# Every 64th message tile of a graph layer fetched by SyncE, row by row

## The chip, the cores and the metric

One core of one Trainium2 chip. The metric is the device time of one execution, in microseconds (us), as the median of several runs. Engines: PE (TensorE), DVE (VectorE), ACT (ScalarE), POOL (GpSimd) and SyncE (SP), which here only waits and starts transfers.

## The reference, cut to what matters

Four layers of message passing over 6250 nodes of 256 features and 100,000 edges sorted by destination, then an attention layer over 131,072 edges that chooses two of four experts for each node. Only the first part is touched:

```
dst = minimum((6250 * uniform(100000) ** 2).astype(int32), 49999)   # sorted, src with it
h = layernorm(x) @ W_in + b_in
for l in range(4):
    msg = segment_sum((h * dinv)[src], dst) * dinv
    z = relu((h + msg) @ Wl[l] + bl[l] + mean(h) @ Wg[l] + bg[l])
    h = layernorm(z) * gamma[l] + beta[l]
x = x + h                                                           # and then the experts
```

## The kernel before

The nodes are 49 blocks of 128 (NB), NP = 6272 rows. A table in DRAM, gnn_table (6272 x 256 f32, one row of 1 KB for each node), holds the messages of a layer. The sorted edges are cut into TILES = 784 tiles of 128. A tile is fetched by one indirect gather of POOL: 128 table rows, one to each partition, into a slot of `got`, a ring of GOT_RING = 64 slots in SBUF (tile n goes to slot n % 64).

A cell is a tile together with one node block that it has edges for. A tile in which a block ends serves more than one cell, so there are M_GNN = 832 cells for 784 tiles, in 104 chunks of CH = 8. For each cell ACT builds a 128 x 128 selection matrix (`hot`), PE multiplies it with the tile's slot (L1090), and DVE adds the 128 x 256 result to the block's sums (L1157). PE and DVE walk over the chunks in hardware loops and load eight slot numbers (`gnn_slot`) or block numbers (`gnn_block`) into registers for each chunk (`load_values`, L120). `gnn_need` tells PE which turn of gathers a chunk needs.

POOL works in TURNS = 98 turns of eight tiles for each layer; its program is written out, without a loop. At turn q (from the eighth on) it waits until chunk q - 2 has been multiplied (`summed`), because that frees the slots, and until turn q - 4 has landed (`landed`); it then issues eight gathers (L977). SyncE (L956) waits in turn for each turn's gathers and raises `landed`, for which PE waits.

```
for q in range(TURNS):
    r = q % SIGNALS
    sp.wait_ge(gathered[r], (l * signals_of(r) + q // SIGNALS + 1) * (16 * CH))
    sp.sem_inc(landed, 1)
```

At a layer's start SyncE also loads weights and biases of the next layer (L937 to L952; L938 and L939 are the two bias rows of 1 x 256). At its end it stores the new table in seven pieces of 896 KB (L960), and POOL waits for these (`table_in`) before the next layer. In layer 0 POOL issues 49 more gathers behind its last turn (L348), for the attention layer.

Ahead of the layers, `list_cells` stores the sorted edge list to DRAM (L461) and works out on DVE the rows, slots, blocks and needs of all cells (L540 to L632), with POOL gathering list rows (L348) for the degrees meanwhile.

Of the kernel before, what the change touches and what calls it, by code (L numbers as in the profile page):

```python
# [5 lines left out]
F32 = mybir.dt.float32  # L6
# [3 lines left out]
I32 = mybir.dt.int32  # L10
# [40 lines left out]
M_GNN = cells_bound(E_GNN, 2 * CH)  # L51
TILES = M_GNN - (NB - 1)
GOT_RING = 64
REGION = 2 * NB * D + EXPERTS * DC * HID + EXPERTS * HM * D


# [61 lines left out]
def load_values(nc, eng, row, most):  # L118

    return nc.values_load_multi_w_load_instructions(  # L120
        row, engines=(eng.engine,), min_val=0, max_val=most,
        skip_runtime_bounds_check_because="the rows come from block_of_tile: a count of blocks, at most NB - 1 by its min")[1]
# [252 lines left out]
def list_cells(nc, t, region, lists, slots):  # L375
# [4 lines left out]
    with ExitStack() as c:  # L380
# [5 lines left out]
        def take(*shape, d=F32, halves=1):  # L386
            n = math.prod(shape) // halves
            at[0] += n
            assert at[0] <= REGION
            a = region[:, at[0] - n:at[0]]  # L390
            if d != F32:
                a = a.bitcast(d)
            names = "abcd"[:len(shape)]
            return a if len(shape) == 1 else a.rearrange(f"p ({' '.join(names)}) -> p {' '.join(names)}", **dict(zip(names[1:], shape[1:])))
# [11 lines left out]
        idx_h = take(FN * P, d=F16, halves=2)  # L406
        tile_i = take(M, d=I32)
        need_i = take(M // CH, d=I32)
        ident_h = take(P, d=F16, halves=2)
        node_h = take(M, d=F16, halves=2)  # L410
        node_f = take(M)
# [33 lines left out]
             "edge_done", "edge_ready", "rows_ready", "zero_ready", "end_ready", "end_done", "ended_ready", "blocks_done",  # L445
             "own_ready", "cells_done", "sqrt_in", "sqrt_out"))
        edge_near_in = sem("near_in_edge")
        BANK = 512
        pieces = [(h, min(BANK, M - h)) for h in range(0, M, BANK)]
        block_ps = lambda h, w: ps[:, h // BANK, 0:w]  # L450
# [7 lines left out]
        @block.sync  # L458
        def _(sp):
            for l in range(LISTS):  # L460
                sp.dma_start(lists[l].rearrange("(p g) e -> p (g e)", g=FN), t.sorted[:, l, :]).then_inc(list_out, 16)  # L461
            sp.wait_ge(zero_ready, SET + 1)
            for k in range(HEADS):
                sp.dma_start(slots.rearrange("(k p s) h -> k p (s h)", p=P, k=HEADS)[k], zero[:, :]).then_inc(slots_out, 16)
            sp.wait_ge(slots_out, 16 * HEADS)
# [69 lines left out]
        def _(ve):  # L535
# [70 lines left out]
            last.then_inc(own_ready, 1)  # L606
            v.tensor_copy(t.gnn_block[:, 0:M], block_f[0:1, 0:M])
            ch.link(v.tensor_tensor(tile_i[0:1, 0:M], cell_iota[0:1, 0:M], block_f[0:1, 0:M], ALU.subtract))
            v.tensor_scalar(t.gnn_slot[:, :], tile_i[0:1, 0:M], GOT_RING - 1, None, ALU.bitwise_and)
            last_tile = tile_i[0:1, 0:M].rearrange("p (m c) -> p m c", c=CH)[:, :, CH - 1]  # L610
            ch.link(v.tensor_scalar(need_i[0:1, :], last_tile, int(math.log2(CH)), None, ALU.arith_shift_right))
            v.tensor_scalar(t.gnn_need[:, :], need_i[0:1, :], float(SET + 1), None, ALU.add)
# [5 lines left out]
            v.tensor_scalar(t.gnn_idx[:, :], idx_h[:, 0:TILES].bitcast(I16), float(-FIELD_BASE), 0.0, ALU.add, ALU.max)  # L618
            ch.link(v.tensor_scalar(node_f[:, 0:M], node_h[:, 0:M].bitcast(I16), float(-FIELD_BASE), None, ALU.add))
            ch.link(v.scalar_tensor_tensor(t.gnn_node[:, 0:M], block_f[:, 0:M], float(P), node_f[:, 0:M], ALU.mult, ALU.subtract))  # L620
            bounds.vector(ve, ch.link, after, below)
            ch.link(v.tensor_tensor(count[:, :], after[:, :], below[:, :], ALU.subtract))
            v.tensor_scalar(degree[:, :], count[:, :], 1.0, -0.5, ALU.add, ALU.mult)
# [252 lines left out]
def gnn_layers(nc, t, second, gat_list, Wl, bl, Wg, bg, gamma, beta, table):  # L876
# [9 lines left out]
    LEAD = -(-(NB - 1) // CH)  # L886
    SIGNALS = 4
    signals_of = lambda r: len(range(r, TURNS, SIGNALS))
    with ExitStack() as c:
        sb = lambda n, s, d=F32: c.enter_context(nc.sbuf_tensor("g_" + n, s, d))  # L890
        sem = semaphores(nc, c, "g_")
# [9 lines left out]
        bias = sb("bias", [P, D])  # L901
        mean_col = sb("mean_col", [P, DC])
        mean_wide = sb("mean_wide", [P, DC, P])
        got = second[:, 0:GOT_RING * D].rearrange("p (a b) -> p a b", b=D)
        hot = sb("hot", [P, 2, CH, P])
        away = sb("away", [P, 2, CH, P])
        spare_space = second[:, NB * D:]
# [14 lines left out]
        hot_ready, summed, added = (two(n) for n in ("hot_ready", "summed", "added"))  # L922
        gathered = [sem(f"gathered{q}") for q in range(SIGNALS)]
        landed = sem("landed")
        near = sb("near", [P, NB * P])
        bounds = node_bounds(nc, t, c, sem, "g_", gat_list, near, second[:, GOT_RING * D:GOT_RING * D + GRP * P], t.whole_gat[:, :], t.whole_gat_i, ps[:, 1, 0:NB])
        attention_step, bounds_done = sem("attention_step"), sem("bounds_done")
        below, after, some_edges, slot_i, at_end = (sb(n, [P, NB]) for n in ("below", "after", "some_edges", "slot_i", "at_end"))
        nc.all_engine_barrier()
# [4 lines left out]
        @block.sync  # L934
        def _(sp):
            def context_weights(l):
                sp.dma_start(wg[:, :, :], Wg[l].rearrange("(c p) d -> p c d", p=P)).then_inc(ctx_in, 16)  # L937
                sp.dma_start(bias_l[:, :], bl[l:l + 1, :]).then_inc(ctx_in, 16)  # L938
                sp.dma_start(bias_g[:, :], bg[l:l + 1, :]).then_inc(ctx_in, 16)  # L939

            context_weights(0)
            sp.dma_start(gam_col[:, :, :], gamma.rearrange("l (c p) -> p l c", p=P), allow_slow_non_contiguous=True).then_inc(cols_in, 16)
            sp.dma_start(bet_col[:, :, :], beta.rearrange("l (c p) -> p l c", p=P), allow_slow_non_contiguous=True).then_inc(cols_in, 16)
            sp.dma_start(gam[:, :], gamma[LAYERS - 1:LAYERS, :].to_broadcast([P, D])).then_inc(last_in, 16)
            sp.dma_start(bet[:, :], beta[LAYERS - 1:LAYERS, :].to_broadcast([P, D])).then_inc(last_in, 16)
            for l in range(LAYERS):
                if l + 1 < LAYERS:
                    sp.wait_ge(ctx_done, SET + l + 1)
                    context_weights(l + 1)
                    if l > 0:  # L950
                        sp.wait_ge(made, SET + l * NG)
                    sp.dma_start(wl[:, :, :], Wl[l + 1].rearrange("(c p) d -> p c d", p=P)).then_inc(wl_in, 16)  # L952
                for q in range(TURNS):
                    r = q % SIGNALS
                    sp.wait_ge(gathered[r], (l * signals_of(r) + q // SIGNALS + 1) * (16 * CH))
                    sp.sem_inc(landed, 1)  # L956
                if l + 1 < LAYERS:
                    for i in range(NG):
                        sp.wait_ge(table_rows, SET + l * NG + i + 1)
                        sp.dma_start(table_v[:, i * GRP:(i + 1) * GRP, :], rows[:, i % 2, :, :]).then_inc(table_in[i % 2], 16)  # L960

        @block.gpsimd
        def _(gp):
            for l in range(LAYERS):
                if l > 0:
                    for k in range(2):
                        gp.wait_ge(table_in[k], l * (16 * IN_HALF[k]))
                    gp.wait_ge(sums_set, SET + l * NG)
                for q in range(TURNS):
                    if q >= RUNS:  # L970
                        m = q - RUNS + LEAD
                        gp.wait_ge(summed[m % 2], SET + l * IT + m // 2 + 1)
                    if q >= SIGNALS:
                        gp.wait_ge(landed, SET + l * TURNS + q - SIGNALS + 1)
                    for j in range(CH):
                        n = q * CH + j
                        gp.indirect_dma_start(  # L977
                            out=got[:, n % GOT_RING, :], out_offset=None, in_=table,
                            in_offset=bass.IndirectOffsetOnAxis(ap=t.gnn_idx[:, n:n + 1], axis=0)).then_inc(gathered[q % SIGNALS], 16)
                if l == 0:  # L980
                    bounds.gpsimd(gp)
# [85 lines left out]
        def _(pe):  # L1067
# [8 lines left out]
            def sums(l):  # L1076
                pe.wait_ge(bias_ready, SET + l + 1)
                if l > 0:
                    pe.wait_ge(table_rows, SET + l * NG)
                with pe.Fori(0, IT) as i:  # L1080
                    for k in range(2):
                        n = l * IT + i
                        slot = load_values(nc, pe, t.gnn_slot[0:1, bass.ds(i * (2 * CH) + k * CH, CH)], GOT_RING - 1)
                        need = pe.value_load(t.gnn_need[0:1, bass.ds(i * 2 + k, 1)], min_val=SET + 1, max_val=SET + TURNS)
                        pe.wait_ge(hot_ready[k], SET + n + 1)

                        pe.wait_ge(added[k], SET + n)
                        pe.wait_ge(landed, need + l * TURNS)
                        for j in range(CH):
                            last = nc.tensor.matmul(half(4 * k, j), hot[:, k, j, :], got[:, bass.ds(slot[j], 1), :].rearrange("p a b -> p (a b)"),  # L1090
                                                    start=True, stop=True)
                        last.then_inc(summed[k], 1)
# [690 lines left out]
def build(nc, a, out):  # L1783
# [11 lines left out]
    with ExitStack() as c:  # L1795
# [27 lines left out]
        t.msg_space = first  # L1823
        t.yT = first.rearrange("p (a b) -> p a b", b=NP)
        t.h = second[:, 0:NB * D].rearrange("p (a b) -> p a b", b=D)
        g = ExitStack()
        gsb = lambda n, s, d=F32: g.enter_context(nc.sbuf_tensor(n, s, d))
        t.gnn_idx = gsb("gnn_idx", [P, TILES], I32)
# [43 lines left out]
```

## Time and profile before

| | us |
|---|---|
| median of 3 runs | 6515.38 (6514.22 to 6515.44) |
| the profiled execution, its own time | 6519.63 |
| its span, first to last instruction | 6517.8 |
| POOL busy | 4169.6 (64%) |
| PE busy | 3532.3 (54%) |
| DVE busy | 2715.0 (42%) |
| ACT busy | 2015.6 (31%) |

The profile is of one execution. Busy time leaves out instructions of the sequencers: register work, waits, and the issuing of transfers by SyncE. A gather of POOL counts as busy while its descriptors are made. "Idle before" is an engine's idle time ahead of a group of instructions, with what ended it; "issue" means that it waited for nothing that the profile shows. A name like SPq or DVEq is the sequencer of that engine.

### The profile page before, as it was taken

How to read it: one execution, taken by the hardware profiler on the slowest of the kernel's cores; microseconds unless marked ns; L12 is line 12 of the kernel's file. 1: busy time of each engine (PE TensorE's matmuls, PEld its weight loads, DVE VectorE, ACT ScalarE, POOL GpSimd, SP SyncE). 2: the span in 40 equal slices, each digit the busy share in tenths (PEclk: the TensorE clock that was granted, in tenths of full speed). 3: DMA queues.
4: the chain of work that ended last, by engine and by line, in shares of the span. 5: the costliest groups of instructions: out<-in, count | busy, mean ns of one | idle time of the engine just before them, and what ended most of it. 6: DMA issues, size and time to landing. Idle time of an engine off the chain costs nothing. (4 is left out here: it accounts for less than half of the span.)

```text
span 6517.8 us, 60301 instructions
## 1 busy us (share of the span) xinstructions
PE 3532.3 (54%) x11172; PEld 2655.2 (41%) x11173; DVE 2715.0 (42%) x6807; ACT 2015.6 (31%) x4828; POOL 4169.6 (64%) x4384
## 2 busy tenths in 40 slices
PE   5212555556555555555665565555634666666520
PEld 3212444445444444444444454444423444444310
DVE  9893333335433333533333343333355122222226
ACT  6002333334333333433333343333331111111100
POOL 0015777777677777277777637777735777777771
PEclk9555777778777777877777777777766888888755
DMA  1003333333333333233333323333314122222244
GB/s 55 0 26 113 105 105 105 105 105 98 106 105 105 105 105 105 81 105 105 105 105 105 92 91 105 105 105 105 105 56 128 37 42 42 42 42 42 42 109 154
DMA packets 322264, 569.27 MB, mean 87 GB/s; under 512 B 85192, under 2 KB 213616, under 8 KB 322016
## 3 DMA queue, kind: packets, MB, share of 16 engines
q0 software_dynamic: 189632, 431.11, 24.6%
q1 hardware_dynamic: 132512, 136.89, 6.3%
q8 instruction: 35, 0.57, 0.0%
q14 instruction: 85, 0.70, 0.0%
HBM read 487.05 MB, written 80.66 MB: 87 GB/s over the span
## 5 line engine op out<-in xcount | busy, mean ns | idle before, releaser
L977 POOL DMA_INDIRECT region<-gnn_table,gnn_idx x3136 | 2976.3, 949 | 1236.7 <-issue 954.8
L1090 PE MATMUL g_ps<-region,g_hot 128*128 x6656 | 2332.2, 527 | 1623.3 <-SPq L956 1589.3
L1090 PEld LDWEIGHTS g_ps<-region,g_hot 128*128 128x128 f32 x6656 | 1794.7, 276 | 2160.8 <-issue 1778.8
L1157 DVE TENSOR_TENSOR region<-region,g_ps 128x256 f32 x3328 | 1399.5, 421 | 2432.1 <-PE g_ps L1090 1980.1
L988 ACT ACTIVATE g_away<-iota_f,gnn_node 128x128 f32<-128x128 f32 x3328 | 1017.2, 388 | 2469.4 <-PE g_ps L1090 2456.5
L1481 POOL DMA_INDIRECT x_got<-gat_table,gat_idx x1024 | 981.7, 959 | 312.2 <-issue 312.2
L1542 PE MATMUL x_ps<-region 128*128 128x448 f32 x896 | 409.4, 617 | 387.9 <-ACT region L1592 383.0
L994 ACT ACTIVATE g_hot<-g_away 128x1024 f32<-128x1024 f32 x416 | 439.6, 1057 | 13.1
L1542 PEld LDWEIGHTS x_ps<-region 128*128 128x128 f32 x896 | 194.1, 220 | 590.2 <-ACT region L1592 402.7
L1645 DVE TENSOR_TENSOR x_e<-x_got,x_adst 128x128 f32<-128x128 f32 x32 | 9.5, 296 | 957.8 <-DMA x_got<-gat_table,gat_idx 957.8
L1554 PE MATMUL x_ps<-region 128*128 128x256 f32 x1568 | 345.8, 381 | 25.4 <-DVE region L1675 25.4
L1554 PEld LDWEIGHTS x_ps<-region 128*128 128x128 f32 x1568 | 299.8, 191 | 75.7 <-issue 35.8
L469 POOL MEMSET region<- 128x128 f32 x1 | 0.2, 207 | 446.3 <-POOLq L455 446.3
L1596 ACT ACTIVATE x_factor<-x_gap 128x256 f32<-128x256 f32 x32 | 13.3, 416 | 874.7 <-DVE x_gap L1656 874.7
L280 DVE TENSOR_TENSOR region<-region 128x512 f32<-128x512 f32 (+1 forms) x223 | 183.6, 823 | 7.6
L281 DVE TENSOR_TENSOR region<-region 128x512 f32<-128x512 f32 (+1 forms) x223 | 181.8, 815 | 0.0
L1592 ACT ACTIVATE region<-x_ps,x_b 128x896 f32<-128x896 f32 x112 | 109.9, 1006 | 183.8 <-PE x_ps L1542 183.5
L1110 PE MATMUL g_ps<-region 128*128 128x256 f32 x588 | 139.1, 396 | 29.6 <-ACT region L1039 29.6
L1298 POOL DMA_INDIRECT slots<-rows,start_slot x49 | 53.6, 1094 | 137.6 <-DVE rows L1330 123.5
L1110 PEld LDWEIGHTS g_ps<-region 128*128 128x128 f32 x588 | 115.5, 199 | 50.2 <-issue 33.9
L1015 ACT ACTIVATE region<-region,dinv 128x256 f32<-128x256 f32 x196 | 81.1, 503 | 108.6 <-DVE region L1157 75.3
L1150 DVE SCALAR_TENSOR_TENSOR region<-g_bias,root,region 128x256 f32 x196 | 95.1, 485 | 36.5 <-DVE region L1157 35.1
(346 smaller groups left out, 2021.0 us busy)
## 6 DMA issues: line engine op xcount, KB each, us to landing
region<-gnn_table,gnn_idx POOLq DMA_INDIRECT x3136, 2.8
gnn_table<-region SPq DMA_DIRECT2D x28, 896.0 KB, 4.4
y<-region SPq DMA_DIRECT2D x28, 896.0 KB, 4.3
region<-y SPq DMA_DIRECT2D x28, 896.0 KB, 11.4
x_got<-gat_table,gat_idx POOLq DMA_INDIRECT x1024, 2.4
res<-x_run SPq DMA_DIRECT2D x32, 384.0 KB, 2.7
region<-in_x SPq DMA_DIRECT2D x7, 896.0 KB, 10.3
a_xg<-in_x SPq DMA_DIRECT2D x7, 896.0 KB
```

The costliest lines, as they stand in the source:

```text
L280: v.tensor_tensor(pairs(out, stride)[:, :, 0, :], low, high, ALU.min)
L281: return v.tensor_tensor(pairs(out, stride)[:, :, 1, :], low, high, ALU.max)
L977: gp.indirect_dma_start(out=got[:, n % GOT_RING, :], out_offset=None, in_=table, in_offset=bass.IndirectOffsetOnAxis(ap=t.gnn_idx[:, n:n + ...
L988: last = nc.scalar.activation(away[:, k, j, :], t.iota_f[:, :], ACT.Abs, bias=t.gnn_node[:, bass.ds(col + j, 1)])
L994: nc.scalar.activation(hot[:, k, :, :].rearrange("p a b -> p (a b)"), away[:, k, :, :].rearrange("p a b -> p (a b)"), ACT.Relu, scale=-1.0 ...
L1090: last = nc.tensor.matmul(half(4 * k, j), hot[:, k, j, :], got[:, bass.ds(slot[j], 1), :].rearrange("p a b -> p (a b)"), start=True, stop= ...
L1110: last = nc.tensor.matmul(half(4, j), hT[:, i % 2, k, j * P:(j + 1) * P], wl[:, k, :], start=(k == 0), stop=(k == DC - 1))
L1157: ins = v.tensor_tensor(m, m, half(4 * k, j), ALU.add)
L1481: gp.indirect_dma_start(out=got[:, n % RING, j, :], out_offset=None, in_=table, in_offset=bass.IndirectOffsetOnAxis(ap=t.gat_idx[:, n * C ...
L1542: last = nc.tensor.matmul(ps[:, 2 * (m % 2) + f, 0:HALF], w1[:, q, k, m * P:(m + 1) * P], t.yT[:, k, i * TOK + f * HALF:i * TOK + (f + 1) ...
L1554: last = nc.tensor.matmul(y_ps(j), hidden[:, u % 2, m, j * P:(j + 1) * P], w2[:, u % EXPERTS, m, :], start=(m == 0), stop=(m == HM - 1))
L1592: nc.scalar.activation(hidden[:, u % 2, m, :].rearrange("p (a b) -> p a b", a=2), ps[:, 2 * (m % 2):2 * (m % 2) + 2, 0:HALF], ACT.Gelu, bi ...
```

## The change

Of each 64 tiles the last one (n % 64 == 63, ROWWISE = 12 in a layer, while g < 12) is no longer gathered by POOL. SyncE fetches its 128 rows with 128 plain transfers of one row each, 16 in each of the ring's eight turns. The row numbers of these tiles are copied from the sorted list in DRAM to one partition (`row_idx`, 12 x 128 numbers) and cleaned on DVE; SyncE loads eight at a time into registers. `got` has a 65th slot: tile 63 of a ring goes to slot 63 or 64 in turn, and `gnn_slot` is made to say so. Ahead of a ring's rows SyncE waits until the chunk that used the slot two rings ago is multiplied. In the ring's last turn it waits for the rows to land (`rowwise`) before it raises `landed`.

```diff
--- before.py
+++ after.py
@@ -51,6 +51,8 @@
 M_GNN = cells_bound(E_GNN, 2 * CH)
 TILES = M_GNN - (NB - 1)
 GOT_RING = 64
+ROWWISE = TILES // GOT_RING
+ROW_SPACE = (GOT_RING + 1) * D + NB // 7 * P
 REGION = 2 * NB * D + EXPERTS * DC * HID + EXPERTS * HM * D
 
 
@@ -386,7 +388,7 @@
         def take(*shape, d=F32, halves=1):
             n = math.prod(shape) // halves
             at[0] += n
-            assert at[0] <= REGION
+            assert at[0] <= NB * D + ROW_SPACE
             a = region[:, at[0] - n:at[0]]
             if d != F32:
                 a = a.bitcast(d)
@@ -406,6 +408,8 @@
         idx_h = take(FN * P, d=F16, halves=2)
         tile_i = take(M, d=I32)
         need_i = take(M // CH, d=I32)
+        slot_rows = take(2, M, d=I32)
+        slot_row = lambda k: slot_rows[0:1, k, :]
         ident_h = take(P, d=F16, halves=2)
         node_h = take(M, d=F16, halves=2)
         node_f = take(M)
@@ -445,6 +449,7 @@
              "edge_done", "edge_ready", "rows_ready", "zero_ready", "end_ready", "end_done", "ended_ready", "blocks_done",
              "own_ready", "cells_done", "sqrt_in", "sqrt_out"))
         edge_near_in = sem("near_in_edge")
+        rows_listed = sem("rows_in_list")
         BANK = 512
         pieces = [(h, min(BANK, M - h)) for h in range(0, M, BANK)]
         block_ps = lambda h, w: ps[:, h // BANK, 0:w]
@@ -459,6 +464,9 @@
         def _(sp):
             for l in range(LISTS):
                 sp.dma_start(lists[l].rearrange("(p g) e -> p (g e)", g=FN), t.sorted[:, l, :]).then_inc(list_out, 16)
+            sp.wait_ge(list_out, 16 * LISTS)
+            sp.dma_start(t.row_idx[0:1, :].bitcast(F32).rearrange("o (g e) -> o g e", e=P),
+                         lists[0].rearrange("(g r) e -> r g e", r=GOT_RING)[GOT_RING - 1:GOT_RING, 0:ROWWISE, :]).then_inc(rows_listed, 16)
             sp.wait_ge(zero_ready, SET + 1)
             for k in range(HEADS):
                 sp.dma_start(slots.rearrange("(k p s) h -> k p (s h)", p=P, k=HEADS)[k], zero[:, :]).then_inc(slots_out, 16)
@@ -606,7 +614,12 @@
             last.then_inc(own_ready, 1)
             v.tensor_copy(t.gnn_block[:, 0:M], block_f[0:1, 0:M])
             ch.link(v.tensor_tensor(tile_i[0:1, 0:M], cell_iota[0:1, 0:M], block_f[0:1, 0:M], ALU.subtract))
-            v.tensor_scalar(t.gnn_slot[:, :], tile_i[0:1, 0:M], GOT_RING - 1, None, ALU.bitwise_and)
+            turn_i, second_i = slot_row(0), slot_row(1)
+            v.tensor_scalar(turn_i, tile_i[0:1, 0:M], int(math.log2(GOT_RING)), 1, ALU.logical_shift_right, ALU.bitwise_and)
+            ch.link(v.tensor_scalar(t.gnn_slot[:, :], tile_i[0:1, 0:M], GOT_RING - 1, None, ALU.bitwise_and))
+            ch.link(v.tensor_scalar(second_i, t.gnn_slot[:, :], float(GOT_RING - 1), None, ALU.is_equal))
+            ch.link(v.tensor_tensor(second_i, second_i, turn_i, ALU.mult))
+            v.tensor_tensor(t.gnn_slot[:, :], t.gnn_slot[:, :], second_i, ALU.add)
             last_tile = tile_i[0:1, 0:M].rearrange("p (m c) -> p m c", c=CH)[:, :, CH - 1]
             ch.link(v.tensor_scalar(need_i[0:1, :], last_tile, int(math.log2(CH)), None, ALU.arith_shift_right))
             v.tensor_scalar(t.gnn_need[:, :], need_i[0:1, :], float(SET + 1), None, ALU.add)
@@ -618,6 +631,9 @@
             v.tensor_scalar(t.gnn_idx[:, :], idx_h[:, 0:TILES].bitcast(I16), float(-FIELD_BASE), 0.0, ALU.add, ALU.max)
             ch.link(v.tensor_scalar(node_f[:, 0:M], node_h[:, 0:M].bitcast(I16), float(-FIELD_BASE), None, ALU.add))
             ch.link(v.scalar_tensor_tensor(t.gnn_node[:, 0:M], block_f[:, 0:M], float(P), node_f[:, 0:M], ALU.mult, ALU.subtract))
+            ve.wait_ge(rows_listed, 16)
+            ch.link(v.tensor_scalar(t.row_idx[:, :], t.row_idx[:, :], mask, None, ALU.bitwise_and))
+            v.tensor_scalar(t.row_idx[:, :], t.row_idx[:, :], float(-FIELD_BASE), 0.0, ALU.add, ALU.max)
             bounds.vector(ve, ch.link, after, below)
             ch.link(v.tensor_tensor(count[:, :], after[:, :], below[:, :], ALU.subtract))
             v.tensor_scalar(degree[:, :], count[:, :], 1.0, -0.5, ALU.add, ALU.mult)
@@ -886,6 +902,10 @@
     LEAD = -(-(NB - 1) // CH)
     SIGNALS = 4
     signals_of = lambda r: len(range(r, TURNS, SIGNALS))
+    ROWS = P // RUNS
+    by_rows = lambda n: n % GOT_RING == GOT_RING - 1
+    missing = lambda l, q: sum(by_rows(n) for layer in range(l + 1) for p in range(q % SIGNALS, TURNS if layer < l else q + 1, SIGNALS)
+                               for n in range(p * CH, (p + 1) * CH))
     with ExitStack() as c:
         sb = lambda n, s, d=F32: c.enter_context(nc.sbuf_tensor("g_" + n, s, d))
         sem = semaphores(nc, c, "g_")
@@ -901,7 +921,7 @@
         bias = sb("bias", [P, D])
         mean_col = sb("mean_col", [P, DC])
         mean_wide = sb("mean_wide", [P, DC, P])
-        got = second[:, 0:GOT_RING * D].rearrange("p (a b) -> p a b", b=D)
+        got = second[:, 0:(GOT_RING + 1) * D].rearrange("p (a b) -> p a b", b=D)
         hot = sb("hot", [P, 2, CH, P])
         away = sb("away", [P, 2, CH, P])
         spare_space = second[:, NB * D:]
@@ -922,8 +942,9 @@
         hot_ready, summed, added = (two(n) for n in ("hot_ready", "summed", "added"))
         gathered = [sem(f"gathered{q}") for q in range(SIGNALS)]
         landed = sem("landed")
+        rowwise = [sem(f"rows_in{k}") for k in range(2)]
         near = sb("near", [P, NB * P])
-        bounds = node_bounds(nc, t, c, sem, "g_", gat_list, near, second[:, GOT_RING * D:GOT_RING * D + GRP * P], t.whole_gat[:, :], t.whole_gat_i, ps[:, 1, 0:NB])
+        bounds = node_bounds(nc, t, c, sem, "g_", gat_list, near, second[:, (GOT_RING + 1) * D:(GOT_RING + 1) * D + GRP * P], t.whole_gat[:, :], t.whole_gat_i, ps[:, 1, 0:NB])
         attention_step, bounds_done = sem("attention_step"), sem("bounds_done")
         below, after, some_edges, slot_i, at_end = (sb(n, [P, NB]) for n in ("below", "after", "some_edges", "slot_i", "at_end"))
         nc.all_engine_barrier()
@@ -951,8 +972,22 @@
                         sp.wait_ge(made, SET + l * NG)
                     sp.dma_start(wl[:, :, :], Wl[l + 1].rearrange("(c p) d -> p c d", p=P)).then_inc(wl_in, 16)
                 for q in range(TURNS):
+                    g, part = divmod(q, RUNS)
+                    if g < ROWWISE:
+                        if part == 0 and g > 1:
+                            m = (g - 2) * RUNS + RUNS - 1 + LEAD
+                            sp.wait_ge(summed[m % 2], SET + l * IT + m // 2 + 1)
+                        if part == 0 and g < 2 and l > 0:
+                            for k in range(2):
+                                sp.wait_ge(table_in[k], l * (16 * IN_HALF[k]))
+                        for p in range(part * ROWS, (part + 1) * ROWS):
+                            if p % CH == 0:
+                                at = load_values(nc, sp, t.row_idx[0:1, g * P + p:g * P + p + CH], NP - 1)
+                            sp.dma_start(got[p:p + 1, GOT_RING - 1 + g % 2, :], table[bass.ds(at[p % CH], 1), :]).then_inc(rowwise[g % 2], 16)
                     r = q % SIGNALS
-                    sp.wait_ge(gathered[r], (l * signals_of(r) + q // SIGNALS + 1) * (16 * CH))
+                    sp.wait_ge(gathered[r], (l * signals_of(r) + q // SIGNALS + 1) * (16 * CH) - 16 * missing(l, q))
+                    if part == RUNS - 1 and g < ROWWISE:
+                        sp.wait_ge(rowwise[g % 2], 16 * P * (l * len(range(g % 2, ROWWISE, 2)) + g // 2 + 1))
                     sp.sem_inc(landed, 1)
                 if l + 1 < LAYERS:
                     for i in range(NG):
@@ -974,6 +1009,8 @@
                         gp.wait_ge(landed, SET + l * TURNS + q - SIGNALS + 1)
                     for j in range(CH):
                         n = q * CH + j
+                        if by_rows(n):
+                            continue
                         gp.indirect_dma_start(
                             out=got[:, n % GOT_RING, :], out_offset=None, in_=table,
                             in_offset=bass.IndirectOffsetOnAxis(ap=t.gnn_idx[:, n:n + 1], axis=0)).then_inc(gathered[q % SIGNALS], 16)
@@ -1080,7 +1117,7 @@
                 with pe.Fori(0, IT) as i:
                     for k in range(2):
                         n = l * IT + i
-                        slot = load_values(nc, pe, t.gnn_slot[0:1, bass.ds(i * (2 * CH) + k * CH, CH)], GOT_RING - 1)
+                        slot = load_values(nc, pe, t.gnn_slot[0:1, bass.ds(i * (2 * CH) + k * CH, CH)], GOT_RING)
                         need = pe.value_load(t.gnn_need[0:1, bass.ds(i * 2 + k, 1)], min_val=SET + 1, max_val=SET + TURNS)
                         pe.wait_ge(hot_ready[k], SET + n + 1)
 
@@ -1823,6 +1860,7 @@
         t.msg_space = first
         t.yT = first.rearrange("p (a b) -> p a b", b=NP)
         t.h = second[:, 0:NB * D].rearrange("p (a b) -> p a b", b=D)
+        t.row_idx = second[0:1, ROW_SPACE:ROW_SPACE + ROWWISE * P].bitcast(I32)
         g = ExitStack()
         gsb = lambda n, s, d=F32: g.enter_context(nc.sbuf_tensor(n, s, d))
         t.gnn_idx = gsb("gnn_idx", [P, TILES], I32)
```

## Rows read from the trace of the kernel before

**Rows 1.** The page, busy time, share of the span and instructions of each engine:

```profile
PE 3532.3 (54%) x11172; PEld 2655.2 (41%) x11173; DVE 2715.0 (42%) x6807; ACT 2015.6 (31%) x4828; POOL 4169.6 (64%) x4384
```

**Rows 2.** The page's groups: count, busy, mean ns, idle before and its releaser:

```profile
L977 POOL DMA_INDIRECT region<-gnn_table,gnn_idx x3136 | 2976.3, 949 | 1236.7 <-issue 954.8
```

**Rows 3.** Timeline inside layer 0: start, us, engine, line, operation, idle before:

```profile
1501.26 0.94 POOL L977 DMA_INDIRECT region<-gnn_table,gnn_idx  x1 [0.30 <-issue]
1503.05 5.38 PE L1090 MATMUL g_ps<-region,g_hot 128*128 x16 [4.74 <-SPq L956]
1508.65 4.36 DVE L1157 TENSOR_TENSOR region<-region,g_ps 128x256 f32 x8 [5.83 <-PE g_ps L1090]
...
1511.28 0.95 POOL L977 DMA_INDIRECT region<-gnn_table,gnn_idx  x1 [0.30 <-issue]
```

**Rows 4.** Waits of SyncE: total us, times, longest:

```profile
SPq L956 <- DMA region<-gnn_table,gnn_idx: 3930.0, 392, 15.5
```

**Rows 5.** Timeline of POOL at the ends of layer 0:

```profile
568.92 0.94 POOL L977 DMA_INDIRECT region<-gnn_table,gnn_idx  x1 [36.64 <-POOLq L929]
...
1550.13 0.94 POOL L977 DMA_INDIRECT region<-gnn_table,gnn_idx  x1 [0.30 <-issue]
...
1614.08 2.58 POOL L348 DMA_INDIRECT g_near<-gat_list,whole_gat_i  x1 [0.30 <-issue]
1655.13 0.95 POOL L977 DMA_INDIRECT region<-gnn_table,gnn_idx  x1 [38.47 <-DMA gnn_table<-region]
```

**Rows 6.** Timeline of SyncE, transfers issued in the setup and in layer 0:

```profile
452.72 0.42 SPq L461 DMA_DIRECT2D gat_list<-region  x1
...
568.69 0.36 SPq L938 DMA_DIRECT2D g_bias_l<-in_L_gnn_bl  x1
...
575.72 0.33 SPq L938 DMA_DIRECT2D g_bias_l<-in_L_gnn_bl  x1
576.09 0.25 SPq L939 DMA_DIRECT2D g_bias_g<-in_L_gnn_bg  x1
```

**Rows 7.** Timeline of SyncE after layer 0's table stores:

```profile
1651.33 1.08 SPq L938 DMA_DIRECT2D g_bias_l<-in_L_gnn_bl  x1
...
1652.45 0.82 SPq L939 DMA_DIRECT2D g_bias_g<-in_L_gnn_bg  x1
```

**Rows 8.** Sequencer instructions by line: ns min/median/max, first and last start:

```profile
L120 DVEq TENSOR_LOAD <-gnn_block x416: 594/599/850, 576.8 to 4812.6; - x139
L1157 DVEq FUSED_REGOPS  x3328: 57/57/57, 586.9 to 4823.6; - x196
L956 SPq EVENT_SEMAPHORE  x392: 17/17/17, 581.1 to 4814.1; - x196
```

**Rows 9.** Transfer queues (packets, MB, share): page; 1000 to 1100; 1651 to 1653.9:

```profile
q1 hardware_dynamic: 132512, 136.89, 6.3%
...
q0 software_dynamic: 3816, 10.44, 36.1%
...
q1 hardware_dynamic: 763, 0.78, 89.5%
```

**Rows 10.** Transfers by line: count, KB each, median us from issue to landing:

```profile
region<-gnn_table,gnn_idx POOLq DMA_INDIRECT x3136, 2.8
...
a_w<-in_L_ffn_W_gat SPq DMA_DIRECT2D x1, 16.0 KB, 1.7
```

**Rows 11.** Timeline of DVE in list_cells:

```profile
479.39 1.02 DVE L608 TENSOR_TENSOR region<-region 1x832 int32<-1x832 f32 x1
480.44 0.58 DVE L609 TENSOR_SCALAR gnn_slot<-region 1x832 int32<-1x832 int32 x1
...
484.08 4.68 DVE L614 CAST region<-cell_ps 128x1024 f16<-128x1024 f32 x1 [2.65 <-PE cell_ps L530]
...
499.00 1.09 DVE L363 TENSOR_TENSOR region<-region,node_key 128x896 f32<-128x896 f32 x1 [2.67 <-DMA region<-gnn_list,cell_whole_i]
...
507.53 1.16 DVE L363 TENSOR_TENSOR region<-region,node_key 128x896 f32<-128x896 f32 x1 [6.32 <-DMA region<-gnn_list,cell_whole_i]
```

## The prediction, made before the changed kernel ran

> **What bounds the kernel.** I read the page first: busy shares, slices, groups. POOL is the busiest engine, 64% of the span [rows 1], and 2976.3 us of that are the 3136 gathers of L977, 784 in each of four layers, each with 0.30 us of "issue" before it and none with a wait on another engine except at a layer's start [rows 2]. The timeline of one stretch in layer 0 then shows what the pace is. A gather takes 0.94 us and the next starts 0.30 us later; eight of them take 1511.28 - 1501.26 = 10.02 us. Beside them PE works 5.38 us on a chunk, and DVE 4.36 us [rows 3]. So nothing but POOL sets the pace inside a layer, and the chunk on PE ends at 1508.43, 2.85 us before POOL starts the turn that waits for that sum. SyncE sits 3930.0 us in L956 waiting for gathers to land [rows 4]: it has time. From first to last gather layer 0 takes 1550.13 + 0.94 - 568.92 = 982.2 us for 784 tiles, 1.253 us a tile [rows 5]. Behind it POOL's 49 gathers of L348 end at 1616.7, and layer 1 starts at 1655.13, after 38.47 us of idling for the table: they have cover [rows 5].
>
> **POOL's part.** ROWWISE = 784 // 64 = 12 tiles of a layer are skipped by POOL. Each is worth the whole period, 1.253 us, because the issue gap goes with the gather: 12 x 1.253 = 15.0 us a layer, 60.1 us in all. It counts in full only while POOL still ends last. A ring then lasts POOL 63 x 1.253 = 78.9 us, a turn of eight tiles 10.0 us, and the turn with tile 63 in it 8.8 us.
>
> **SyncE's part.** For each such tile SyncE issues 128 transfers of one row (1 KB, one partition to one partition), 16 in each of the eight turns, each with a row number from a register, and ahead of each eight a load of eight registers. It does so before it waits for the turn's gathers and raises landed, so PE's start, and through `summed` POOL, are queued behind these issues. The trace has no transfer of SyncE with an address from a register, so the price is bounded by parts.
>
> The issue itself: the two bias loads (1 x 256 f32, 1.0 KB, one partition, the row's own size and shape) took 0.36, 0.33 and 0.25 us in layer 0, two of these while POOL was gathering [rows 6]. The next one started 0.04 us after the end (575.72 + 0.33 to 576.09). A whole 512 KB store took 0.42 [rows 6]. After layer 0, behind 896 KB stores, the same bias loads took 1.08 and 0.82 [rows 7]. The address: one FUSED_REGOPS of 57 ns stands ahead of each DVE addition, whose block number comes from a register; loading eight registers takes 0.60 us; SyncE's own wait or increment 17 ns [rows 8]. So:
>
> - lowest: 0.25 + 0.04 + 0.06 = 0.35 us a row; a turn is 16 x 0.35 + 2 x 0.60 + 0.1 = 6.9 us
> - taken: 0.36 + 0.04 + 0.06 = 0.46 a row; a turn is 7.4 + 1.3 = 8.7 us
> - high: 0.42, with two register operations for a DRAM address: 0.42 + 0.04 + 0.12 = 0.58; a turn is 10.6 us
> - highest: 1.08 + 0.04 + 0.06 = 1.18; a turn is 20.2 us
>
> I take the second. The 1.08 was measured with the transfer engines 89.5% full of SyncE's own queue, while the gather loop fills them to 36.1% [rows 9], and the bias loads of 575 us had the gathers beside them. The load added is small: the hardware queue's 132512 packets took 6.3% of 16 engines' span [rows 9], 0.063 x 16 x 6517.8 / 132512 = 0.05 us each, so 128 rows are 6.4 us of even a single engine's time in a ring of 78.9 us.
>
> Where does it tip? At a ring's end SyncE also waits for the rows to land; the quickest small transfer landed 1.7 us after its issue [rows 10]. So SyncE needs 8 turns + 2 us, to fit into 78.9 us: a turn of at most 9.6 us, a row of at most (9.6 - 1.3) / 16 = 0.52 us. Taken: 8 x 8.7 + 2 = 71.6 us, 91% of the ring. Above 0.52 the layer goes by SyncE: 96 turns x T, plus 12 x 2 us of landing and two free turns of 10 us, 96 T + 44. That equals today's 982 at T = 9.77, a row of 0.53. So there is a cliff: full gain up to 0.52, loss from 0.53.
>
> **The eighth turn.** Landed for it now needs the rows too: 8.7 + 1.7 = 10.4 us after the landing before, where the seven gathers need 8.8. PE starts 1.6 us late. POOL's slack is 2.85 us, so it costs nothing; without that slack it would cost 1.6 us x 48. It matters only while chunk m needs turn m, before eight blocks have ended; destinations are 6250 u squared, so the first 1024 nodes hold sqrt(1024 / 6250) = 40% of the edges, about five rings of the 12; later the slack is a turn more.
>
> **The ends of a layer.** In layer 0 SyncE reaches its rows only after its loads, at 576.4, where POOL started at 568.92. Turn 0 is then raised some 4 us late, and SyncE, at 8.7 against 10.0 a turn, is level within three turns, before POOL's first wait on a sum at turn 8: nothing. In later layers SyncE waits for the same table stores as POOL. The wait for the row slot (two in turn) asks for a chunk three turns old: nothing. The last two turns of a layer have no rows, so its end is unchanged.
>
> **The setup.** SyncE's list transfer (12 rows of 512 B) lies beside POOL's tables and DVE's first work. On DVE there are four operations on one partition by 832 more, priced by their neighbours at 0.58 (tensor with constants) and 1.02 (two tensors): 2 x 0.58 + 2 x 1.02 = 3.2 us, most of it in the 2.65 us that DVE idles for PE; and two over 1536 columns, 2 x 0.58 x 1536 / 832 = 2.1 us. What is left, 0.6 + 2.1 us, disappears in the 2.67 and 6.32 us idles of the next stage, where DVE waits for POOL's list gathers [rows 11], whose row numbers were ready before. Cost nothing; without that cover 5.3 us.
>
> **The sum.** Profiled execution 6519.6 - 60.1 = 6459.5; the median of the runs is 4.2 us below it, so 6455.3. I add 1 us for stalls at the start and forecast **6456 us**.
>
> **What the Trainium skill would make of it.** The traces' nearest row says that a small transfer lands in 1.7 us [rows 10] and that gathers, 1.25 us apart, land 2.8 us after issue [rows 3, 10], so at least two are under way at a time and latency is covered. The Trainium skill, DMA: Bandwidth & Descriptors, Anatomy of one DMA, puts about 2.0 us fixed on a transfer, mostly the write's confirmation, and in Queues, rings and completion order it says that an engine's semaphore increment lands only after all its earlier writes. The engines that carry a row meet that order 128 times in a ring. With 2.0 us each and nothing overlapped a turn would be 16 x 2.0 + 1.3 = 33.3 us, a layer 96 x 33.3 + 44 = 3241, the kernel some 15,550 us; with overlap the sum above stands. The trace agrees so far with overlap, for gathers.
>
> **Rivals.**
> - *A row costs SyncE more than 0.53 us.* For it: a register address was never seen on SyncE, 0.42 us for wide transfers, and 0.82 to 1.08 behind a full queue. Against: the two quiet bias loads. At 0.58: 96 x 10.6 + 44 = 1062 a layer, 80 over 982, +318: 6833 us. At 1.18: 96 x 20.2 + 44 = 1983, +4004: 10,520 us. Its near part, up to 0.56 a row (T = 10.25, 1028 a layer), ends at 6700.
> - *Rows land one after another.* The increments of one engine's rows hold up the next row; at 1.7 us each a turn takes 16 x 1.7 + 1.3 = 28.5, a layer 2780, +7190: 13,700 us. Against: overlap of the gathers. The Trainium skill's two sections above are its support.
> - *Partial gain.* The eighth turn comes later than the slack: T = 9.6 and a landing of 2.8 give 9.6 + 2.8 - 8.8 = 3.6, 0.75 over; x 5 rings x 4 layers = 15 us: 6471. With each of 48 rings stalled about 0.75 us, 6492.
> - *No change in time.* The row price falls between 0.52 and 0.53, so that both pace alike: 6515.
>
> **Chances.** Full gain, 6450 to 6462: 0.64, because three quiet rows stand against unknown address work. Partial, up to 6500: 0.07. No change: 0.03. SyncE just over, to 6700: 0.08; far over: 0.13; rows one by one: 0.05. About 0.2%, 13 us, is what a measurement can tell from no change; so faster 0.71, same 0.03, slower 0.26. The range 6450 to 6700 leaves 0.18 out; the likeliest case's own is 6450 to 6462.
>
> **What the changed profile would show.** 3088 gathers at L977, still 1.25 us apart with "issue" alone before them; about 967 us from first to last in a layer; SyncE's row transfers at 0.25 to 0.4 us, with 0.4 to 0.5 from start to start; SyncE still waiting for gathers in most turns; PE late by 1 to 2 us in each eighth. If instead gathers wait for landed, PE waits for SyncE with no gather late, and turns are longer than 10 us, the first rival holds; if the row issue lengthens within a turn while landings stretch, the second. A program of some 12,000 more instructions on SyncE could also show gaps for fetching; POOL's own written-out 3136 gathers run with none [rows 2].

## The result, and the profile after

| | us |
|---|---|
| before, median of 4 runs | 6514.8 (6513.98 to 6515.44) |
| changed, median of 4 runs | 6453.25 (6450.45 to 6455.38) |
| ratio | 0.9906, 95% interval 0.9892 to 0.992 |

The change makes the kernel 61.5 us faster; 6456 was forecast. The profiled executions differ by more, spans of 6517.8 and 6448.8. First the page of the changed kernel: its gathers and products, and its transfer queues.

```profile
L1014 POOL DMA_INDIRECT region<-gnn_table,gnn_idx x3088 | 2924.5, 947 | 1225.1 <-issue 976.8
L1127 PE MATMUL g_ps<-region,g_hot 128*128 x6656 | 2319.9, 525 | 1571.0 <-SPq L991 1534.3
...
q1 hardware_dynamic: 144824, 143.22, 6.8%
```

POOL has 48 gathers less than in [rows 2], 3088 against 3136. The hardware queue carries 144824 packets against 132512 in [rows 9].

What POOL waited for (total us, times, longest):

```profile
POOL region L1014 <- issue: 976.8, 3082, 37.2
...
POOL region L1014 <- DMA gnn_table<-region: 247.4, 3, 104.7
...
POOL region L1014 <- PE g_ps L1127: 1.0, 3, 0.3
```

All but six gathers still follow with nothing but "issue" before them. Three waited for a product, 1.0 us in all (0.3 of each is the ordinary gap, so 0.1 us was lost), and none for SyncE. What is bought is the whole period of each missing gather. POOL's timeline at layer 2, first and last gather:

```profile
2710.37 0.94 POOL L1014 DMA_INDIRECT region<-gnn_table,gnn_idx  x1 [103.77 <-DMA gnn_table<-region]
...
3675.24 0.94 POOL L1014 DMA_INDIRECT region<-gnn_table,gnn_idx  x1 [0.30 <-issue]
```

The same two of the kernel before:

```profile
2743.47 0.95 POOL L977 DMA_INDIRECT region<-gnn_table,gnn_idx  x1 [103.84 <-DMA gnn_table<-region]
...
3724.72 0.95 POOL L977 DMA_INDIRECT region<-gnn_table,gnn_idx  x1 [0.30 <-issue]
```

That is 965.8 us against 982.2, 16.4 less, where twelve gathers at 1.253 are 15.0. The rest is a gather that is 2 ns shorter (947 against 949 ns on average), 1.5 us over 772 of them.

SyncE, its rows' instructions by kind, its register loads, and its raising of `landed`, whose record at a ring's end holds the wait for the rows (ns min/median/max):

```profile
L986 SPq FUSED_REGOPS  x6144: 37/37/51, 577.7 to 4728.0; - x199
L986 SPq MOVE region<-gnn_table x6144: 29/29/38, 577.8 to 4728.0; - x199
L986 SPq DMA_DIRECT2D region<-gnn_table x6144: 224/225/303, 577.9 to 4728.1; - x199
...
L122 SPq TENSOR_LOAD <-region x768: 683/708/934, 576.9 to 4724.1; - x192
...
L991 SPq EVENT_SEMAPHORE  x392: 17/17/1468, 585.6 to 4749.8; - x196
```

And a stretch of its timeline that is one group of eight rows, then how long it still waited for gathers:

```profile
1079.06 3.13 SPq L986 DMA_DIRECT2D region<-gnn_table  x8
...
SPq L991 <- DMA region<-gnn_table,gnn_idx: 618.3, 341, 11.3
```

Eight rows from first start to last end take 3.13 us, so (3.13 - 0.23) / 7 = 0.41 us a row. With a load of 0.71 and some 0.07 between instructions, and 0.05 more for the first row after a load, a turn is 16 x 0.41 + 2 x 0.83 = 8.2 us, of POOL's 10.0. Of the 3930.0 us of [rows 4] SyncE has 618.3 left.

DVE in the setup:

```profile
482.56 1.01 DVE L622 CUSTOM_DVE_ANT_0 gnn_slot<-gnn_slot,region 1x1664 uint16<-1x1664 uint16 x1
...
484.23 4.68 DVE L627 CAST region<-cell_ps 128x1024 f16<-128x1024 f32 x1 [0.26 <-PE cell_ps L538]
...
492.15 1.03 DVE L635 TENSOR_SCALAR region<-region 1x1536 int32<-1x1536 int32 x1
493.21 0.95 DVE L636 TENSOR_SCALAR region<-region 1x1536 int32<-1x1536 int32 x1
...
498.79 1.12 DVE L365 TENSOR_TENSOR region<-region,node_key 128x896 f32<-128x896 f32 x1 [0.25 <-DMA region<-gnn_list,cell_whole_i]
...
507.51 1.14 DVE L365 TENSOR_TENSOR region<-region,node_key 128x896 f32<-128x896 f32 x1 [6.47 <-DMA region<-gnn_list,cell_whole_i]
```

The 2.65 us idle of [rows 11] has shrunk to 0.26 and the 2.67 us one to 0.25, and the third stands as it was (6.47): the additions lie inside DVE's waits.

### The profile page after: what moved, and what is told of

Same layout as the page of the kernel before. It is cut to its first block and busy times, and to the rows that moved or that the text cites. A ratio compares the mean times of both kernels' runs of the same rounds, so it can differ in the third digit from the quotient of the medians.

```text
span 6448.8 us, 79469 instructions
## 1 busy us (share of the span) xinstructions
PE 3526.4 (55%) x11172; PEld 2651.4 (41%) x11173; DVE 2721.6 (42%) x6813; ACT 2015.7 (31%) x4828; POOL 4113.1 (64%) x4336
## 3 DMA queue, kind: packets, MB, share of 16 engines
q1 hardware_dynamic: 144824, 143.22, 6.8%
## 5 line engine op out<-in xcount | busy, mean ns | idle before, releaser
L1014 POOL DMA_INDIRECT region<-gnn_table,gnn_idx x3088 | 2924.5, 947 | 1225.1 <-issue 976.8
L1031 ACT ACTIVATE g_hot<-g_away 128x1024 f32<-128x1024 f32 x416 | 439.6, 1057 | 13.1
```

Source lines behind the costliest of these rows:

```text
L1014: gp.indirect_dma_start(out=got[:, n % GOT_RING, :], out_offset=None, in_=table, in_offset=bass.IndirectOffsetOnAxis(ap=t.gnn_idx[:, n:n + ...
L1031: nc.scalar.activation(hot[:, k, :, :].rearrange("p a b -> p (a b)"), away[:, k, :, :].rearrange("p a b -> p (a b)"), ACT.Relu, scale=-1.0 ...
```

## The experiments

The theory: POOL's period is the price of a gather; SyncE's rows are free as long as its turn is shorter than POOL's, and set the pace above. Its rivals: the rows take something from the gathers or from PE's start; a turn of SyncE near the pace already costs; the slack of three turns absorbs a slow SyncE. Each time stands beside the kernel before, run on the same chip.

**The row fetch without its use.** POOL gathers all tiles again; SyncE's rows go to the 65th slot, which no product reads.

```diff
-    by_rows = lambda n: n % GOT_RING == GOT_RING - 1
+    by_rows = lambda n: False
-            v.tensor_tensor(t.gnn_slot[:, :], t.gnn_slot[:, :], second_i, ALU.add)
-... sp.dma_start(got[p:p + 1, GOT_RING - 1 + g % 2, :], ...
+... sp.dma_start(got[p:p + 1, GOT_RING, :], ...
```

> POOL gathers all 784 tiles again and SyncE still fetches its rows, into a slot that no product reads. If the row fetch is free beside the gathers, the time is that of the kernel before, 6515 within 6 us, with gathers 1.25 us apart. If the rows take something from the gathers' transfers or hold up landed, it is above 6530: 1.5 us for each of the first five rings of a layer would be 30 us, for every ring 72 us.

Measured: 6517.85 us against 6515.23, ratio 1.0005 (0.9996 to 1.0015). Its gathers:

```profile
L1013 POOL DMA_INDIRECT region<-gnn_table,gnn_idx x3136 | 2970.3, 947 | 1239.6 <-issue 992.6
```

6144 row transfers beside the gathers leave their duration at 947 ns. Nothing measurable is taken from them: 2.6 us more, with an interval from 3 less to 10 more. This trace also gives the price of a gather without the 2 ns in its way. From first to last gather its four layers are 3925.4 us together, those of the changed kernel 3864.9. That is 60.5 less for 48 gathers, 1.26 us each.

**The use without the row fetch.**

```diff
-                        for p in range(part * ROWS, (part + 1) * ROWS):
-                            ...
+                        if part == 0:
+                            sp.dma_start(got[:, GOT_RING - 1 + g % 2, :], table[g * P:(g + 1) * P, :]).then_inc(rowwise[g % 2], 16)
-                        sp.wait_ge(rowwise[g % 2], 16 * P * (
+                        sp.wait_ge(rowwise[g % 2], 16 * (
```

> The 128 row transfers of a tile are one transfer of 128 fixed table rows (other rows than the reference's), so SyncE has next to nothing to do. If the rows are hidden entirely, the time is that of the changed kernel, 6453 within 6 us, and the product of each eighth turn starts 1.5 us earlier with no gain. If part of the gain was eaten by the rows, it is below 6440.

This kernel leaves out the choice of the rows: its sums take in wrong messages. Measured: 6450.31 us (6448.85 to 6452.73), ratio 0.9901 (0.9884 to 0.9917), with 3835.9 us of SyncE's time spent waiting for gathers. That is 2.9 us under the changed kernel, inside the spread of both. The eighth turn is where the rows would be seen. PE in this kernel, and then in the changed one, in the same turn (starts of the layer 569.36 and 569.42):

```profile
1043.90 8.86 PE L1125 MATMUL g_ps<-region,g_hot 128*128 x32 [3.56 <-SPq L989]
```

```profile
1045.68 8.86 PE L1127 MATMUL g_ps<-region,g_hot 128*128 x32 [4.21 <-SPq L991]
```

With the rows PE starts 1.7 us later, counted from each layer's start, and the kernel is no slower for it. This turn is among the latest: over all 48 ring ends `landed` is raised 0.3 to 1.8 us later than without the rows, 1.1 on average.

**More loads: four, two and one number at a time.** The row transfers stay the same; SyncE's turn gets longer.

```diff
-                            if p % CH == 0:
-                                at = load_values(nc, sp, t.row_idx[0:1, g * P + p:g * P + p + CH], NP - 1)
+                            if p % 4 == 0:
+                                at = load_values(nc, sp, t.row_idx[0:1, g * P + p:g * P + p + 4], NP - 1)
```

and so with 2 and 1.

> Row numbers loaded four at a time. From 0.41 us a row and 0.71 us for a load of eight (0.30 for one and 0.59 for eight on PE, so about 0.51 for four, with 0.12 around it): a turn of SyncE is 16 x 0.41 + 4 x 0.63 = 9.1 us, under the 9.6 where it would tip. Cliff theory: no change, 6453 within 6 us. Rival, that any approach to the pace costs in each eighth turn: 9.1 + 1.7 - 8.8 = 2.0 us late, under the slack of 2.85; if there were no slack, 2.0 x 20 = 40 us more, 6493.

Measured: 6454.83 us, ratio 0.9907 (0.9891 to 0.9924). No loss (POOL's gaps beyond the ordinary 0.3 us sum to 1.5 us in the whole trace), though little of SyncE's waiting is left:

```profile
SPq L991 <- DMA region<-gnn_table,gnn_idx: 308.3, 274, 11.3
```

> Row numbers loaded two at a time: a turn of SyncE is 16 x 0.41 + 8 x 0.55 = 11.0 us, over the cliff. A layer goes by SyncE, 96 x 11.0 + 44 = 1100 us against 982 before, so +472: 6987 us, with POOL waiting for landed. Rival, that SyncE's pace is absorbed by the turns of slack: 6453.

Measured: 7707.48 us in two runs, ratio 1.183 (1.1806 to 1.1853). The direction is that of the theory, the size is not: +1192 instead of +472. The load of two was mis-sized, at 0.43 us (0.55 with its surroundings). SyncE's loads in the runs with four, two and one:

```profile
L122 SPq TENSOR_LOAD <-region x1536: 457/556/782, 578.4 to 4729.0; - x192
```

```profile
L122 SPq TENSOR_LOAD <-region x3072: 633/732/911, 578.0 to 5989.8; - x192
```

```profile
L122 SPq TENSOR_LOAD <-region x6144: 426/494/708, 579.6 to 6963.7; - x199
```

A load of two takes 0.73 us, longer than one of four (0.56) or of one (0.49), and about as long as one of eight (0.71). With 0.82 us a load a turn is 16 x 0.41 + 8 x 0.82 = 13.1 us, and 96 T + 44 gives 1302 a layer, 320 over 982: 7795, 1% above the measurement. POOL now waits for both:

```profile
POOL region L1014 <- SPq L991: 637.1, 199, 5.0
POOL region L1014 <- PE g_ps L1127: 601.4, 149, 28.2
```

> Row numbers loaded one at a time. A load of two took 0.73 us on SyncE, more than one of four (0.56); a load of one is 0.30 on PE. So a turn of SyncE is between 16 x (0.41 + 0.42) = 13.3 and 16 x (0.41 + 0.80) = 19.4 us; by 96 T + 44 the time is 6515 + 4 x (96 T + 44 - 982): 7870 to 10,210 us, and it should follow from the turn that its own trace shows.

Measured: 8684.45 us in one run, inside the bounds. With a load of 0.49 and 0.15 around it and the first row, T = 16 x (0.41 + 0.57 to 0.64) = 15.7 to 16.8; the rule gives 8790 at 15.7, about 1% too much, and 9212 at 16.8. The trace decides for the first: `landed` is raised every 15.7 us (median).

**Half a microsecond past the pace.**

```diff
+                            w = 2 if p % 16 < 4 else 4
-                            if p % CH == 0:
+                            if p % w == 0:
-                                at = load_values(nc, sp, t.row_idx[0:1, g * P + p:g * P + p + CH], NP - 1)
+                                at = load_values(nc, sp, t.row_idx[0:1, g * P + p:g * P + p + w], NP - 1)
```

> Numbers loaded four at a time, but twice two for the first four rows of each turn. With the loads measured in the two runs before (a group of four rows with one load of four 2.28 us, two rows with one load of two 1.62) a turn of SyncE is 3 x 2.28 + 2 x 1.62 = 10.1 us: just over 9.8, where it should overtake. By 96 T + 44 a layer is 1012 against 982, +120: 6635 us, where a turn of 9.1 changed nothing. Rival, that the turns of slack absorb half a microsecond a turn: 6454.

Measured: 6612.82 us against 6513.03, ratio 1.0154 (1.0137 to 1.0171), where 6635 was expected. A turn of 9.1 us costs nothing, one of 10.1 (the trace's median is 10.1 too) costs more than the whole gain: the cliff is there. POOL hardly shows it. Its stalls are small, and the layer's end shows the rest, because POOL runs up to three turns ahead of landed. First gathers of layers 2 and 3:

```profile
2800.42 0.94 POOL L1015 DMA_INDIRECT region<-gnn_table,gnn_idx  x1 [127.71 <-DMA gnn_table<-region]
...
3906.58 0.95 POOL L1015 DMA_INDIRECT region<-gnn_table,gnn_idx  x1 [126.87 <-DMA gnn_table<-region]
```

From one to the other are 1106.2 us. Before, the first gathers of layer 2 and 3 were 1085.1 us apart (3828.58 - 2743.47), and POOL's idle ahead of layer 2 was 103.84. So a layer counts 982 + 21 = 1003, and 1003 - 96 x 10.1 = 33. The constant of the rule is nearer 30 than 44. The trace shows where: the wait for the rows adds 1.3 us at a ring's end, 15 for the twelve where 24 were taken, and SyncE is through the two turns without rows in 0.2 us where 20 were taken, since their gathers had long landed. In their place the end of the layer has grown: from the last raising of `landed` to the next layer's first gather are 116 us, against 100 before. By the turns that the traces show between ring ends (10.15 us here, 13.05 with two numbers, 15.58 with one), the three runs give constants of 29, 25 and 28.

**All rows in the first half of a ring.**

```diff
-                        for p in range(part * ROWS, (part + 1) * ROWS):
+                        for p in range(part * 2 * ROWS, (part + 1) * 2 * ROWS) if part < RUNS // 2 else ():
```

> A ring's 128 rows issued in its first four turns, 32 in each, none in the last four. If only SyncE's total in a ring counts (8.2 x 8 = 65 us against 79), nothing changes: 6453. If each turn's landed counts, the first four turns take 32 x 0.41 + 4 x 0.8 = 16.3 us, landed is 25 us behind by the fourth, and POOL stalls by what goes over its slack: 22 us in each of the first five rings, 10 in the next two, none later: (5 x 22 + 2 x 10) x 4 = 520, 6973 us.

Measured: 6742.25 us, ratio 1.0352 (1.0332 to 1.0373): 289 over the changed kernel with the same number of instructions on SyncE. So the ring's total does not decide alone. The size was too high by 80%. POOL's waits in the first two rings of layer 0:

```profile
646.82 0.94 POOL L1014 DMA_INDIRECT region<-gnn_table,gnn_idx  x1 [5.77 <-SPq L991]
...
668.79 0.96 POOL L1014 DMA_INDIRECT region<-gnn_table,gnn_idx  x1 [13.52 <-PE g_ps L1127]
...
703.56 0.94 POOL L1014 DMA_INDIRECT region<-gnn_table,gnn_idx  x1 [5.04 <-PE g_ps L1127]
...
720.52 0.94 POOL L1014 DMA_INDIRECT region<-gnn_table,gnn_idx  x1 [7.26 <-PE g_ps L1127]
...
737.49 0.94 POOL L1014 DMA_INDIRECT region<-gnn_table,gnn_idx  x1 [7.28 <-PE g_ps L1127]
```

The first ring loses 18.7 us (5.77 + 13.52 less twice 0.3), the second 18.7 as well (5.04 + 7.26 + 7.28 less three times 0.3), not 22. In total it waited 285.9 us for products in 52 places. That later rings lose less as blocks end was expected, but it comes sooner than taken. Cut into stretches of 63 gathers, POOL's gaps beyond the ordinary in each of layers 1 to 3 are 26 to 28 us in the second stretch, 14 in the third, 15 in the fourth, 4 in the fifth, 4 to 6 in the sixth and none in the others. That is 66 us a layer (78 in layer 0, where the wait for SyncE comes first), against 5 x 22 + 2 x 10 = 130 expected. Why the slack is there from the fifth stretch on stays open.

**Sixteen numbers at a time.** `p % 16` and `p + 16` in the place of CH.

> Row numbers loaded sixteen at a time, everything else as changed. A load of sixteen was 1.23 us in the run of every 56th tile, two of eight are 2 x 0.71: a turn of SyncE is 16 x 0.41 + 1.23 + 0.15 = 7.9 us instead of 8.2. The time stays at 6453 within 6 us.

Measured: 6459.55 us in two runs, against 6459.43 of the changed kernel on the same chip (below). A load of sixteen took 1.14 us here. Time that SyncE saves is worth nothing here.

**Every 56th tile.** Fourteen tiles a layer, two slots of their own behind the 64, rows spread over seven turns, loads of sixteen.

```diff
-ROWWISE = TILES // GOT_RING
+EVERY = GOT_RING - CH
+ROWWISE = TILES // EVERY
-    by_rows = lambda n: n % GOT_RING == GOT_RING - 1
+    until = lambda part: P * part // (EVERY // CH)
+    by_rows = lambda n: n % EVERY == EVERY - 1
-                        for p in range(part * ROWS, (part + 1) * ROWS):
+                        for p in range(until(part), until(part + 1)):
-... sp.dma_start(got[p:p + 1, GOT_RING - 1 + g % 2, :], ...
+... sp.dma_start(got[p:p + 1, GOT_RING + g % 2, :], ...
```

> Every 56th tile by rows (14 in a layer instead of 12), in two slots of its own behind the 64, rows spread over seven turns, numbers loaded sixteen at a time. Cliff theory: a turn of SyncE is 18.3 x 0.41 + 1.14 x 1.2 = 8.9 us, 7 x 8.9 + 1.7 = 64 us against POOL's 55 x 1.251 = 68.8, so 8 gathers less are 10.0 us less: 6443 us. The slow last turn is 8.9 + 1.7 - 8.8 = 1.8 us late, under the slack. Rival: a load of sixteen costs 2 us or more and SyncE paces: above 6453.

Measured: 6451.26 us, ratio 0.9906 (0.9889 to 0.9922); 8 us more than expected. It is 61.8 us under its own kernel before, and the changed kernel was 61.5 under its own: no further gain shows. So both ran side by side:

> The changed kernel once more, beside the next one on the same chip: 6453 within 6 us.

> Every 56th tile by rows once more. Its trace has two gathers a layer less and at most 1.5 us of stalls in a layer. If the gather's period is the price, it is 10 us under the run beside it, less 1 to 2 us for its longer setup; if the earlier result (6451) was no accident and something takes the gain back, it is within 3 us of it.

Measured: the changed kernel 6459.43 us (6456.54 to 6461.14), ratio 0.9912 (0.9899 to 0.9926); every 56th tile 6449.73 (6448.88 to 6450.01), ratio 0.9896 (0.9881 to 0.9911). The runs do not overlap and the difference is 9.7 us, near the 10.0 of eight gathers less. How much of it the gathers gave is read from the layers. From first to last gather the four layers sum to 3867.3 us in the changed kernel's trace and to 3859.6 in this one, 7.7 less: 10.0 for the gathers, less 3.1 of POOL's waits. The first pair of traces gives nearly the same, 3864.9 and 3857.5. The stretch behind the last gather, which the change does not touch, took between 1702 and 1707 us in the traces of all kernels of about this time, and such a spread is enough to hide the gain in the first run. So the traces give 7 to 8 us for the eight gathers, and the 9.7 is near the forecast partly by luck. It is the fastest version.

```profile
L1024 POOL DMA_INDIRECT region<-gnn_table,gnn_idx x3080 | 2919.0, 948 | 1225.7 <-issue 969.9
```

## Why the prediction was right, step by step

- **The bound and the gain.** 48 periods of 1.253 us, 60.1, against 61.5 measured in the runs. For eight more gathers the layers gave 7.7 us, 3.1 having gone to waits. This is the step that carries the result, and the two half experiments agree: the rows alone cost nothing that shows, the missing gathers alone give all of it. The 1 us added for stalls at the start did not come: POOL lost 0.1 us.
- **SyncE's price.** 8.7 us a turn was taken and 8.2 measured, but by two errors that cancel in part. A row is 0.41 us, not 0.46: the issue is 0.225, below even the lowest bias load of [rows 6], the address is two instructions (0.037 and 0.029), and three gaps take 0.12 together where one of 0.04 was taken. A load of eight is 0.71 on SyncE, not the 0.60 of DVE in [rows 8]. The bound of 1.08 never appeared; the longest row issue is 0.303.
- **The cliff.** Forecast at a row of 0.52 to 0.53, turns of 9.6 to 9.77. Found between 9.1 (free) and 10.1 (+100 us). With the constant at 30 instead of 44 it is (982 - 30) / 96 = 9.9. The mis-sized terms are the landing (15 us for 24) and the two free turns (0.2 for 20), and a later end of the layer (16) was left out.
- **Rows one after another.** Fell. Rows start every 0.41 us in a group of eight, and at a ring's end SyncE waits at most 1.47 us for the last of them. From the last row's issue to its landing are 0.225 + at most 1.47 = 1.7 us, as for the small transfer of [rows 10], so several rows are under way at a time. The Trainium skill, DMA: Bandwidth & Descriptors, Queues, rings and completion order, says that an engine's increment lands only after all its earlier writes. The trace shows no pace lost by that order. The Trainium skill, DMA: Bandwidth & Descriptors, Anatomy of one DMA, puts about 2.0 us fixed on a transfer issued by GpSimd (POOL), and the prediction carried it over to SyncE's. The longest here stays below it, at 1.7 us.
- **The eighth turn.** 1.6 us late forecast, 1.1 measured on average against the kernel without rows (at most 1.8), since the turn is 8.2 and not 8.7; no cost, as forecast.
- **The ends of a layer.** In layer 0 `landed` is first raised 16.2 us after the first gather (585.6 - 569.4) where it was 12.2 before (581.1 - 568.9): the 4 us late of the forecast, at no cost.
- **The setup.** Right in that it is hidden. DVE's two row operations took 1.03 and 0.95 for 2.1 forecast. Two waits became 2.39 and 2.42 us shorter, 4.8 for the 5.3 of the forecast, and took up all of it: the third wait ends at 507.51 where it ended at 507.53.
- **Gaps for fetching code.** None showed. The instruction queue carried 236 packets for 85, but within a group of eight no two rows start more than 0.88 us apart.
- **The profiled execution** moved by 69.0 us in span, 7.5 more than the medians. 66 of it lie in the layers (3931.2 against 3864.9 us from first to last gather), 6 of them as gathers 2 ns shorter, which the later profiles show too (946 to 948), one with all 784 tiles among them. Only one execution of the kernel before was profiled, so whether that is the spread between executions stays open.

## What to carry to other kernels

When one engine issues at a fixed period and another only waits, moving one item in n is worth about the full period for each, as long as the helper's own turn stays under the leader's; compare turns, not shares, and spread the helper's work evenly, since the leader's slack is a matter of single turns. The loss beyond the edge is much steeper than the gain before it: measure the helper's parts by size, since they need not grow with size.

## What the runs showed of the hardware that was not expected

- A register load on SyncE from SBUF took 0.49 us for one number, 0.73 for two, 0.56 for four, 0.71 for eight and 1.14 for sixteen (1.23 with every 56th tile). Two are dearer than four; no run shows why.
- A row transfer of 1 KB from the DRAM table to one partition is two packets: 12,312 more in the hardware queue (144824 - 132512), which is 2 x 6144 + 24, the 24 for the list of 12 rows. By size they are 6144 more of 1 KB and 6156 more of 4 bytes, so each row has one data packet and one small one, its increment by all that the counts show. The Trainium skill, DMA: Bandwidth & Descriptors, Why a DMA increments its semaphore by 16 and not by 1, says that of a transfer issued by SyncE only the engines that it uses post an increment. The packet counts agree, with one engine to a row.
- The first row issue after a register load took longer than the rest: with a load before every row the median issue was 0.255 us, with one in eight 0.225.
